# Second attention of a fused block: products behind the next unit's first scores and in the ring's banks

### What is the reference?

```python
# x: 64 sequences x 32 tokens x 512; all in float32
y  = cond(x)                  # grouped attention with rope, 32 heads of 128, 8 kv heads, LoRA on q, k, v, o
a  = attn(y)                  # the second attention, on 32 heads of 16:
#   q, k, v = y @ w_q.T, y @ w_k.T, y @ w_v.T    (per head, no mask)
#   p = softmax(q k.T / sqrt(16));  out = (p v) @ w_o.T
x1 = x + a
h  = cond2(x1)                # x1 @ W.T + 2 * sum over the two routed experts of gate * (x1 @ A_e.T) @ B_e.T
out = x1 + ffn(h)             # the same form with another router and a bias
```

### What was edited?

The products of a unit move behind the first scores of the next unit, and their output goes to the four banks of the ring instead of `att`; each ring bank is opened again only when its last use has been taken out, for the products when all four quarters of them have been split (`o2_ok`). The second half of a unit's scores follows the products. The turned values, and then keys, queries and values of the next unit, follow the second scores, and the blocks of the chunk before come behind these, each in one piece, with their VectorE and ScalarE work at the end of the unit; the taking of the router's logits is cut off from the rest of the routing. At the end two of the last-but-one chunk's blocks go ahead of the last chunk's router. Scores, softmax halves and keys of the second attention get buffers of their own.

```diff
-    o += [("sq", 0), ("sk", 0)]
+    o += [("sk", 0), ("sq", 0), ("sv", 0)]
     for u in range(UNITS):
         c, hb = divmod(u, KC)
-        o += [("sv", u)]
         if u == 0:
             o += [(n, STEPS - 1) for n in ("ho", "y0", "y1", "y2", "y3")]
-            o += [(f"b{j}", CHUNKS - 1) for j in range(KC)]
+            o += [("svT", u)] + [(f"b{j}", CHUNKS - 1) for j in range(KC)]
+        else:
+            if c > 1 and hb == 0:
+                o += [("G1", c - 2)]
+            o += [(f"pv{b}", u - 1) for b in range(BANKS)] + [("svT", u)]
+        if u < UNITS - 1:
+            o += [("sk", u + 1), ("sq", u + 1), ("sv", u + 1)]
         if c:
-            o += [[("out0", c - 1), ("out1", c - 1)],
+            o += [[(f"out{j}", c - 1) for j in range(KC)],
                   [("R0", c - 1), ("A0", c - 1), ("L0", c - 1)],
-                  [("G0", c - 1), ("m0", c - 1)],
+                  [("G0", c - 1)] + [(f"m{j}", c - 1) for j in range(KC)],
                   [("R1", c - 1), ("A1", c - 1), ("L1", c - 1)]][hb]
-        o += [("svT", u)]
-        if u < UNITS - 1:
-            o += [("sq", u + 1), ("sk", u + 1)]
-        if c and hb == 0:
-            o += [("out2", c - 1), ("out3", c - 1)]
-        if c > 1 and hb == 0:
-            o += [("G1", c - 2)]
         if c > 1 and hb == 1:
             o += [(f"f{j}", c - 2) for j in range(KC)]
-        if c and hb == 2:
-            o += [("m1", c - 1), ("m2", c - 1), ("m3", c - 1)]
     c = CHUNKS - 1
-    o += [(f"out{j}", c) for j in range(KC)] + [("G1", c - 1)]
-    o += [("R0", c), ("A0", c), ("L0", c)] + [(f"f{j}", c - 1) for j in range(KC)]
+    o += [(f"pv{b}", UNITS - 1) for b in range(BANKS)] + [(f"out{j}", c) for j in range(KC)]
+    o += [("G1", c - 1), ("f0", c - 1), ("f1", c - 1), ("R0", c), ("A0", c), ("L0", c), ("f2", c - 1), ("f3", c - 1)]
...
-USE, PIECE_OF, PIECES, FINAL = {}, {}, [], []
-for _n, _name in enumerate(ORDER):
-    USE[_name] = _n % BANKS, _n // BANKS
+USE, FREED, LAST, PIECE_OF, PIECES, FINAL = {}, {}, {}, {}, [], []
+_bank, _uses, _frees, _last = 0, [0] * BANKS, [0] * BANKS, [None] * BANKS
+for _name in ORDER:
+    _bank = 0 if _name[0] == "pv0" else _bank
+    _frees[_bank] += _name[0][:2] != "pv"
+    USE[_name], FREED[_name], LAST[_name] = (_bank, _uses[_bank]), _frees[_bank], _last[_bank]
+    _uses[_bank] += 1
+    _last[_bank] = _name
+    _bank = (_bank + 1) % BANKS
...
-        ring = [ctx.enter_context(nc.psum_tensor(f"ring{b}", [P, CT], F32)) for b in range(BANKS)]
+        banks = ctx.enter_context(nc.psum_tensor("ring", [P, BANKS, CT], F32))
+        ring = [banks[:, b, :] for b in range(BANKS)]
...
-            return att[quarter(r), :, :].rearrange("p b (a g t) -> p b a g t", a=TILES, g=GROUP)[:, :, :, r, :]
+            return banks[quarter(r), :, :].rearrange("p b (a g t) -> p b a g t", a=TILES, g=GROUP)[:, :, :, r, :]
...
                 assert next(order) == name, name
-                b, n = USE[name]
-                if n:
-                    pe.wait_ge(ring_free[b], n)
+                if LAST[name] is not None:
+                    taken(LAST[name])
                 if name in PIECE_OF:
                     pe.wait_ge(lo_ok, ready(PIECE_OF[name]))
-                return ring[b]
+                return ring[USE[name][0]]
             def full(name, ins):
                 ins.then_inc(ring_full[USE[name][0]], 1)
             def taken(name):
-                b, n = USE[name]
-                pe.wait_ge(ring_free[b], n + 1)
+
+                if name[0][:2] == "pv":
+                    pe.wait_ge(o2_ok, name[1] * 4 + 4)
+                else:
+                    pe.wait_ge(ring_free[USE[name][0]], FREED[name])
...
-                if q:
-                    pe.wait_ge(s_evac, soft2(u, 0) * 4 + 4)
-                elif u:
-                    pe.wait_ge(o2_ok, u * 4)
+                if u or q:
+                    pe.wait_ge(s2_evac, u * 8 + q * 4)
                 else:
                     pe.wait_ge(o_ok, STEPS * 4)
                 for t in range(TILES):
-                    for i, (k, x) in enumerate(((k_hi, q2_hi), (k_lo, q2_hi), (k_hi, q2_lo))):
+                    for i, (k, x) in enumerate(((k2_hi, q2_hi), (k2_lo, q2_hi), (k2_hi, q2_lo))):
                         for r in range(GROUP):
                             ins = nc.tensor.matmul(att[:, r, tile(t)], k[quarter(r), tile(t)], x[quarter(r), q, tile(t)],
                                                    start=i == 0, stop=i == 2)
-                ins.then_inc(s_full, 1)
+                ins.then_inc(s2_full, 1)
...
             def values2(u):
+                out = [opened((f"pv{b}", u)) for b in range(BANKS)]
                 pe.wait_ge(p_ok, soft2(u, 1) + 1)
-                pe.wait_ge(s_evac, soft2(u, 1) * 4 + 4)
                 taken(("svT", u))
                 for t in range(TILES):
-                    heads = slice(t * GROUP, (t + 1) * GROUP)
                     for q in range(2):
-                        for i, (v, p) in enumerate(((v2_hi, p_hi), (v2_lo, p_hi), (v2_hi, p_lo))):
+                        for i, (v, p) in enumerate(((v2_hi, p2_hi), (v2_lo, p2_hi), (v2_hi, p2_lo))):
                             for b in range(4):
-                                ins = nc.tensor.matmul(att[:, b, tile(t)], v[q][quarter(b), t, :],
-                                                       p[q][quarter(b), heads, :],
+                                ins = nc.tensor.matmul(out[b][:, tile(t)], v[q][quarter(b), t, :],
+                                                       p[quarter(b), q, t * GROUP:(t + 1) * GROUP, :],
                                                        start=q == 0 and i == 0, stop=q == 1 and i == 2)
-                ins.then_inc(pv2_full, 1)
+                                if (t, q, i) == (TILES - 1, 1, 2):
+                                    full((f"pv{b}", u), ins)
...
+            def middle(c):
+
+                base(0, 0, c)
+                base(0, 1, c)
+                up(0, 0, c)
+                up(0, 1, c)
+                for j in (2, 3):
+                    base(0, j, c)
+                    up(0, j, c)
+
             def unit(u):
+
                 c, hb = divmod(u, KC)
-                values2(u - 1) if u else values(STEPS - 1)
-                proj2("sv", u)
+                scores2(u, 0)
                 if u == 0:
                     for which in ("ho", "y0", "y1", "y2", "y3"):
                         wo(which, STEPS - 1)
+                if c > 1 and hb == 0:
+                    turn_gates(1, c - 2)
+                if u:
+                    values2(u - 1)
+                scores2(u, 1)
+                taken(("sv", u))
+                turn(("svT", u), lambda t: v_f[:, tile(t)])
+                if u == 0:
+                    lora_o(CHUNKS - 1)
+                if u < UNITS - 1:
+                    for which in ("sk", "sq", "sv"):
+                        proj2(which, u + 1)
                 if c and hb == 0:
-                    out2(0, c - 1)
-                if c and hb == 1:
-                    logits(0, c - 1)
+                    for j in range(KC):
+                        out2(j, c - 1)
+                if c and hb in (1, 3):
+                    logits(hb // 2, c - 1)
+                    down(hb // 2, c - 1)
+                    turn_logits(hb // 2, c - 1)
                 if c and hb == 2:
                     turn_gates(0, c - 1)
-                if c and hb == 3:
-                    logits(1, c - 1)
-                scores2(u, 0)
-                if u == 0:
-                    lora_o(CHUNKS - 1)
-                if c and hb == 0:
-                    out2(1, c - 1)
-                if c and hb == 1:
-                    down(0, c - 1)
-                if c and hb == 2:
-                    base(0, 0, c - 1)
-                    up(0, 0, c - 1)
-                if c and hb == 3:
-                    down(1, c - 1)
-                scores2(u, 1)
-                if c and hb == 1:
-                    turn_logits(0, c - 1)
-                if c and hb == 3:
-                    turn_logits(1, c - 1)
-                taken(("sv", u))
-                turn(("svT", u), lambda t: v_f[:, tile(t)])
-                if u < UNITS - 1:
-                    proj2("sq", u + 1)
-                    proj2("sk", u + 1)
-                if c and hb == 0:
-                    out2(2, c - 1)
-                    out2(3, c - 1)
-                if c > 1 and hb == 0:
-                    turn_gates(1, c - 2)
+                    middle(c - 1)
                 if c > 1 and hb == 1:
                     for j in range(KC):
                         base(1, j, c - 2)
                         up(1, j, c - 2)
-                if c and hb == 2:
-                    for j in (1, 2, 3):
-                        base(0, j, c - 1)
-                        up(0, j, c - 1)
...
-                act.wait_ge(pv2_full, u + 1)
+                for b in range(BANKS):
+                    full((f"pv{b}", u))
...
```

(283 more changed lines are left out.)

41 lines of the change are left out of this document (10 added, 31 removed).

### Where does the old version spend its time?

How to read it: one execution, slowest core, us unless ns; L and a number is a source line. 1 busy time by engine, 2 the same in 40 slices (tenths; PEclk the granted TensorE clock), 3 DMA queues, 4 the chain that set the end, 5 groups by cost and what they waited for, 6 DMA issues and landing times.

```text
span 1964.0 us, 29707 instructions
## 1 busy us (share of the span) xinstructions
PE 1823.4 (93%) x11680; PEld 1493.5 (76%) x11680; DVE 1290.8 (66%) x1954; ACT 860.1 (44%) x1496; POOL 989.6 (50%) x708
## 2 busy tenths in 40 slices
PE   6689999999999999999999999999769888988877
PEld 5568888878888878888887888877657776777766
DVE  4897767677677676777667776776555665465542
ACT  4335434434444443444444444444445554554621
POOL 6446565665666655665565656653123323423330
PEclk9899999999999999999999999999779888988989
DMA  5123232332332323222323223223121121312311
GB/s 175 57 73 91 88 93 77 89 106 88 97 93 83 91 78 113 89 88 85 94 86 103 85 90 97 86 73 102 44 84 55 52 64 61 115 45 65 110 34 43
DMA packets 77321, 164.09 MB, mean 84 GB/s; under 512 B 8832, under 2 KB 9088, under 8 KB 76160
## 3 DMA queue, kind: packets, MB, share of 16 engines
q1 hardware_dynamic: 77184, 162.21, 26.7%
HBM read 153.78 MB, written 8.39 MB: 83 GB/s over the span
## 4 chain that ended last, share of the span: by engine, by line
PE 74%; DVE 14%; ACT 4%; issue 3%; POOL 3%; DMA 1%; POOLq 0%; SPq 0%; ACTq 0%; DVEq 0%
PE ring L414 21%; PE ring L415 20%; PE ring L416 20%; PE att L563 4%; PE att L483 2%; ACT sT L709 2%; PE att L414 2%; PE att L416 2%; PE att L415 1%; DVE sc L1122 1%; POOL w_lo L1362 1%; PE att L550 1%; DVE pT L1124 1%; DVE s_max L1113 1%; DVE sc L1114 1%
## 5 line engine op out<-in xcount | busy, mean ns | idle before, releaser
L1362 POOL TENSOR_TENSOR w_lo<-raw,w_hi 128x512 fp32r<-128x512 f32 (+1 forms) x472 | 698.0, 1492 | 579.3 <-ACT w_hi L709 579.0
L414 PE MATMUL ring<-act_hi,w_hi 128*128 128x512 f32 x1200 | 490.4, 409 | 36.4 <-POOL w_lo L1362 14.7
L415 PE MATMUL ring<-act_hi,w_lo 128*128 128x512 f32 x1200 | 479.6, 400 | 0.0
L416 PE MATMUL ring<-act_lo,w_hi 128*128 128x512 f32 x1200 | 478.3, 399 | 0.0
L709 ACT ACTIVATE w_hi<-raw 128x512 fp32r<-128x512 f32 (+1 forms) x472 | 310.6, 677 | 86.2 <-PE ring L416 42.6
L414 PEld LDWEIGHTS ring<-act_hi,w_hi 128*128 128x128 f32 x1200 | 233.5, 195 | 91.7 <-issue 17.4
L414 PE MATMUL ring<-o_hi,w_hi 128*128 128x512 f32 x704 | 280.1, 398 | 14.9 <-DVE o_lo L1079 9.1
L1362 POOL TENSOR_TENSOR q_lo<-roping,q_hi 128x512 fp32r<-128x512 f32 x128 | 166.2, 1298 | 243.1 <-ACT q_hi L709 243.1
L415 PE MATMUL ring<-o_hi,w_lo 128*128 128x512 f32 x704 | 276.6, 393 | 0.0
L416 PE MATMUL ring<-o_lo,w_hi 128*128 128x512 f32 x704 | 275.8, 392 | 0.0
L416 PEld LDWEIGHTS ring<-act_lo,w_hi 128*128 128x128 f32 x1200 | 232.2, 194 | 51.3
(11 more groups left out here) (120 smaller groups left out, 2652.4 us busy)
## 6 DMA issues: line engine op xcount, KB each, us to landing
raw<-in_stream SPq DMA_DIRECT2D x232, 320.0 KB, 2.9
raw<-in_stream SPq DMA_DIRECT2D x240, 256.0 KB, 2.6
raw<-in_xT SPq DMA_DIRECT2D x16, 256.0 KB, 2.6
y_T<-y_acc SPq DMA_DIRECT2D x4, 1024.0 KB, 4.9
raw<-y_T SPq DMA_DIRECT2D x16, 256.0 KB, 2.9
x<-in_xT SPq DMA_DIRECT2D x16, 256.0 KB, 4.1
out_T<-x SPq DMA_DIRECT2D x4, 1024.0 KB, 4.4
roping<-in_idx SPq DMA_DIRECT2D x1, 768.0 KB, 6.8
```

The lines of the kernel that those rows point to most:

```text
L414: nc.tensor.matmul(out, w[0], x[0], start=start, stop=False)
L415: nc.tensor.matmul(out, w[1], x[0], start=False, stop=False)
L416: return nc.tensor.matmul(out, w[0], x[1], start=False, stop=stop)
L1362: return nc.gpsimd.tensor_tensor(out, whole, f(hi), ALU.subtract)
```

### How long did it take before?

| what | value |
| --- | --- |
| median of three runs | 1966.61 us |
| the profiled execution | 1965.95 us, span 1964.0 us |
| TensorE busy | 1823.4 us (93%) |
| VectorE, ScalarE, GpSimd busy | 1290.8, 860.1, 989.6 us |
| TensorE busy from 0 to 1414 us, mean granted clock | 1356.51 us, 0.98 |
| 1500 to 1540 us | 34.80 of 40 us, clock 0.80 |
| 1540 to 1580 us | 37.11 of 40 us, clock 0.97 |
| 1660 to 1700 us | 39.73 of 40 us, clock 1.00 |
| 1740 to 1780 us | 37.92 of 40 us, clock 0.81 |
| 1820 to 1860 us | 39.73 of 40 us, clock 1.00 |
| 1900 to 1964 us | 54.11 of 64 us, clock 0.94 |

### What happened to the run time?

The kernel needs nearly the same time, 0.26% more.

The changed kernel takes 1970.73 us (median of 20 runs, 1966.77 to 1972.2), the kernel before beside it 1965.34 us (20 runs, 1959.83 to 1971.31). The ratio is 1.0026 with a 95% interval of 1.0017 to 1.0034: slower, by about 5 us. The profiled executions lie closer together: 1966.77 us with a span of 1965.0 us after (the shortest of the 20 runs), 1965.95 us with a span of 1964.0 us before.

A forecast was written before the change was run, and what follows sets the result against it. Behind 1414 us it took TensorE as busiest engine and held up by the softmax chain's waits; 1966.6 - 43 + 51 + 15 + 9 - 15 = 1983.6 us, predicted as 1983 us, range 1945 to 2008.

The forecast's parts named there:

- the held banks: Turned values wait until all four quarters of the products are split: about 3.4 us in each of 15 units, some 51 us added.
- the clock: Small matmuls run slower behind waits, about 3 us lost each; twelve such waits go, fifteen come: 9 us added.
- Removed waits: TensorE's waits for low probabilities and score copies behind 1414 us: 33.1 - 9.5 + 19.7 = 43 us off the path.
- The score copies: Second scores wait behind the products instead of standing idle, taking off the 19.7 us wait for score copies.
- The probabilities: Products no longer wait for low probabilities, 33.1 us, except in the last unit, whose 9.5 us stays.
- The routing at the end of units: Where routing ends a unit, five times, it delays VectorE and ScalarE by about 3 us more: 15 us added.
- The tail: Two blocks ahead of the router at the end, and logits freed earlier, give back about 15 us.

### Why was the prediction wrong in size?

The forecast was slower, by some 17 us; the kernel became slower by 5 us. The mechanism foreseen was the one that acted, the wait for the held banks, but two terms of the sum were too large (51 us for this wait, which took 37.1, and 9 us for the clock, which cost next to nothing) and one was left out (15.5 us more of wait for the first layer's gated values).

**Main cause.** The change trades one wait for another. It takes the wait for the low probabilities from 42.3 to 9.5 us, that for the score copies from 22.3 to 12.1 and that for the router's first operation from 11.0 to 0.6. But the products now fill all four banks of the ring, and everything behind the second scores needs one: TensorE stands 37.1 us in 15 units until VectorE has split the products. With the banks opened when only the high parts were out (the low part of the products left out), and nothing else moved, this wait was 9.2 us and the kernel took 1940.61 instead of 1970.73 us. So these 28 us of wait turn a kernel that would be 1.2% faster than before (ratio 0.988) into one that is 0.26% slower (ratio 1.0026). A second, smaller cause: ScalarE's high part of the gated values stands behind the loading of the next chunk; moved ahead of it, the kernel took 1957.34 us.

**Removed waits: right in sum, by luck.** The prediction took 43 us off the waits for probabilities and score copies, counted from 1414 us on. Counted so, 35.9 us went. It is 43.0 us (32.8 and 10.2) only from 1340 us on, with the first units of the second attention, whose waits the prediction had not counted. Nor did they go where it was said. The score copies, reckoned to cost nothing more, kept 12.1 us: 4.2 us in a unit without other blocks, the rest in six units with them. The probabilities kept 9.5 us, the very number foreseen, but not in the last unit: four of the first units wait 2.4 us each. The last unit's wait fell from 9.5 to 0.6 us, since the router's matmuls, which used to lie between its scores, now lie behind them and cover the softmax.

**The held banks: right in kind, too large.** The prediction put 3.4 us in each of 15 units, 51 us; seven units show 3.38 or 3.39 us, the others 1.24 to 2.56, in sum 37.1 us. What failed is that the cover was reckoned at full clock for all units. In five units the products and the second scores run at half clock, behind a wait just ahead of the products; they take longer, while ScalarE and VectorE do not. The first softmax half is then done before the products are (1407.8 and 1409.2 us in one such unit), the split follows the high parts at once, and the wait shrinks to 1.24 or 1.25 us. In three more the second scores stand behind a wait of 2.6 to 4.2 us for the score copies and run wholly or partly at half clock, which leaves 2.12 to 2.56 us. The 3.4 us themselves came out right, but not from the terms named: score copies of 2.44 us and three operations of 0.75 us are 4.7 us, and the split's own 2.8 us come on top, where the prediction has 4.9 us for all. In the run the copies lay beside the products, so the three operations and the split alone made the 5.0 us from the end of the products (1782.9) to the end of the split (1787.9).

**The clock: too large.** Three more waits than go were to cost 9 us of slow clock, at 3 us each. There were more waits indeed, and the clock stood at half for longer (0.945 in the mean of the span, 0.952 before), but mostly while TensorE had nothing to run. Of its busy time 154 us lie at half clock, 148 us before, which is 2.6 us lost; from 1340 us on it is 135 for 137 us, 1.4 us won. Pricing the clock by the count of waits was the mistake; a wait has no fixed price (the last section shows three). From 1374 us on the products' matmuls went from 364 to 327 ns in the mean, since few of them have a wait right ahead now; those of the scores went from 298 to 312 ns and those of the turned values from 330 to 427 ns. TensorE's busy time as a whole fell by 7.4 us (1823.4 to 1816.0) for the same 11,680 matmuls; the clock does not account for that, and why stays open.

**The routing at the end of units: right in sum, partly by luck.** 15 us were reckoned, 3 us at each of five places; the gates of the second layer waited 8.5 us and the products behind them 4.5 us, which is 13 us at two places.

**Left out: the gate of the first layer.** The wait for its low part grew from 5.0 to 20.5 us, because the refill that used to stand at the start of the next unit was moved ahead of it, with the next chunk's inputs in it. This could have been seen in the diff, by writing down ScalarE's order for that unit and asking what each item ahead waits for. It hid part of the other two errors.

**The tail.** 15 us were to come back from the router's logits and the end; the logits gave 10.4 us, and from the first of the last unit's products to the end the kernel takes 88.8 us, where it took 94.0. These 15.6 us are as reckoned.

Together: the held banks were 14 us too large; 9 us of slow clock stood where TensorE's busy time fell by 7.4, 16 us too much; the routing was 2 us too large; 15.5 us of the gate were missing. That leaves some 17 us too much, against 16 between the forecast and the change in the profiled executions and 12 in the medians.

### What carries over to other kernels?

When a result moves into buffers that other work passes through, the buffers' next use becomes the thing to check: write down who empties them, in what order that engine works, and what TensorE has to do meanwhile that needs none of them. Here 1.5 us of matmuls stood against 5 us of emptying. And when a refill or another long item moves ahead in an engine's program, look at every short item that now stands behind it: 0.6 us of copying waited 5.3 us for a load that was needed only a unit later.

### What did the runs show of the hardware?

Which wait lowers the clock is not read from its length alone. At the same place of the program, behind the same second scores at full clock, the changed kernel waited 3.38 us. The granted clock fell within this wait and was 0.50 for 3.8 us more (1788.06 to 1791.90 us), and the matmuls of 512 columns took 0.63 us each (timeline of the changed kernel):

```profile
1789.37 0.63 PE L422 MATMUL ring<-act_hi,w_lo 128*128 128x512 f32 x1
```

With the banks opened earlier the wait was 1.04 us, and they took 0.63 us all the same, at a granted clock of 0.50 for 2.9 us (1763.29 to 1766.20 us; timeline of the kernel that opens the banks behind the high parts):

```profile
1764.60 0.63 PE L422 MATMUL ring<-act_hi,w_lo 128*128 128x512 f32 x1
```

With the split put first the wait was 2.08 us, twice as long, yet the granted clock was 1.00 in the wait and behind it (1772.30 to 1777.00 us), and they took 0.40 us, which is their time at full clock (timeline of the kernel with the split first):

```profile
1775.09 0.40 PE L422 MATMUL ring<-act_hi,w_lo 128*128 128x512 f32 x1
```

Why the clock fell in two of the three is not settled by these runs. A fixed price of slow clock for each wait therefore has no ground here. Nor does the mean clock of a stretch tell how many matmuls ran slowly, since it counts idle time too: from 1340 us on it fell with the change from 0.87 to 0.85, while TensorE's busy time at half clock went from 137 to 135 us. Idle time, busy time and the clock within the busy time are to be read apart.
